# Row maxima of attention from the rounded rows alone, two heads side by side in TensorE

**Profiler page.** How to read it: one execution, slowest core, us unless ns; L and a number is a source line. 1 busy time by engine, 2 the same in 40 slices (tenths; PEclk the granted TensorE clock), 3 DMA queues, 4 the chain that set the end, 5 groups by cost and what they waited for, 6 DMA issues and landing times.

```text
span 210.9 us, 3840 instructions; the slowest of 8 cores (208.3 to 210.9 us)
## 1 busy us (share of the span) xinstructions
PE 203.1 (96%) x1420; PEld 143.7 (68%) x1420; DVE 126.2 (60%) x333; ACT 130.7 (62%) x263; POOL 79.9 (38%) x66
## 2 busy tenths in 40 slices
PE   5989999999999999999999999999999999999994
PEld 1434555565665666566566565469999999988884
DVE  2664878467764766657747602574594296386732
ACT  2079968885865885856758688147666916973200
POOL 8189878495763096441623517000101010110000
PEclk9999999999999999999999999999999999999999
DMA  6999938889499799988200000460598999099202
GB/s 120 235 219 311 255 69 250 193 247 290 176 198 220 202 313 284 236 228 290 104 3 0 0 3 0 145 258 0 107 278 227 272 289 224 3 193 165 44 0 99
DMA packets 7898, 35.58 MB, mean 169 GB/s; under 512 B 1468, under 2 KB 2876, under 8 KB 5704
## 3 DMA queue, kind: packets, MB, share of 16 engines
q1 hardware_dynamic: 6584, 29.58, 49.2%
q0 software_dynamic: 720, 5.24, 12.8%
q10 hardware_dynamic: 576, 0.53, 1.3%
HBM read 28.69 MB, written 0.52 MB: 139 GB/s over the span
## 4 chain that ended last, share of the span: by engine, by line
PE 85%; DMA 5%; POOL 3%; DVE 3%; issue 2%; ACT 1%; SPq 0%; ACTq 0%; POOLq 0%
PE ps_o L1140 18%; PE ps_max L1045 14%; PE ps_max L1269 11%; PE ps_s L1269 11%; PE ps_s L1119 10%; PE ps_o L1286 10%; DMA k_raw<-k 5%; PE ps_o L1102 3%; POOL k_stack L390 3%; PE ps_s L1079 2%; PE ps_m L1054 1%; PE ps_max L1119 1%; PE ps_s L1129 1%; DVE xn L562 1%; PE ps_m L1286 1%
## 5 line engine op out<-in xcount | busy, mean ns | idle before, releaser
L811 DVE TENSOR_REDUCE max_part<-ps_max 128x1 f32<-128x512 f32 (+1 forms) x80 | 49.3, 646 | 19.8 <-PE ps_max L1045 19.2
L727 ACT ACTIVATE probs<-ps_s 128x512 f32<-128x512 f32 (+4 forms) x85 | 41.7, 531 | 21.7 <-PE ps_s L1119 10.5
L1045 PE MATMUL ps_max<-k_stack,q_stack 96*128 96x512 f32 (+2 forms) x112 | 44.6, 424 | 1.0 <-POOL k_stack L390 0.6
L1140 PE MATMUL ps_o<-probs,v_ones 128*33 128x256 f32 (+4 forms) x364 | 42.7, 353 | 0.0
L390 POOL TENSOR_TENSOR k_stack<-k_raw,k_stack 32x512 fp32r<-32x512 f32 (+4 forms) x25 | 31.5, 1276 | 12.9 <-ACT k_stack L610 12.8
L1045 PEld LDWEIGHTS ps_max<-k_stack,q_stack 96*128 96x128 f32 x112 | 20.2, 189 | 17.3 <-issue 7.2
L1119 PE MATMUL ps_s<-q_stack,k_stack 97*128 97x256 f32 (+1 forms) x170 | 28.6, 286 | 0.1
L1140 PEld LDWEIGHTS ps_o<-probs,v_ones 128*33 128x33 f32 (+1 forms) x364 | 17.0, 110 | 16.4 <-issue 3.5
L494 POOL TENSOR_TENSOR w_early_lo<-w_early_raw,w_early_hi 128x512 fp32r<-128x512 f32 x16 | 20.3, 1277 | 19.0 <-ACT w_early_hi L682 19.0
L1119 PEld LDWEIGHTS ps_s<-q_stack,k_stack 97*128 97x128 f32 (+1 forms) x170 | 24.0, 185 | 3.2 <-ACT probs L727 1.5
L682 ACT ACTIVATE w_early_hi<-w_early_raw 128x512 fp32r<-128x512 f32 x32 | 20.1, 627 | 0.8 <-DMA w_early_raw<-w_down 0.8
(11 more groups left out here) (165 smaller groups left out, 400.0 us busy)
## 6 DMA issues: line engine op xcount, KB each, us to landing
k_raw<-k SPq DMA_DIRECT2D x8, 600.8 KB, 9.5
w_early_raw<-w_down SPq DMA_DIRECT2D x4, 1024.0 KB, 12.5
w_early_lo<-w_down POOLq DMA_DIRECT2D x4, 1024.0 KB, 11.2
v_ones<-v SPq DMA_DIRECT2D x4, 858.0 KB, 12.8
k_stack<-kT_hi SPq DMA_DIRECT2D x16, 200.2 KB, 4.7
w_early_raw<-w_gate SPq DMA_DIRECT2D x2, 1024.0 KB, 11.5
w_early_raw<-w_up SPq DMA_DIRECT2D x2, 1024.0 KB, 14.3
kT_raw<-kT SPq DMA_DIRECT2D x2, 801.0 KB, 8.2
```

The costliest lines, as they stand in the source:

```text
L727: act.activation(probs[0:K, e % P_RING, :, q0:SQ], score_bank(u, kt)[0:K, :].rearrange("p (h q) -> p h q", h=2)[:, :, q0:SQ], ACT.Exp, sca ...
L811: dve.tensor_reduce(part, bank[:, 0:w], AX.X, ALU.max).then_inc(max_read, 1)
L1045: pe.matmul(bank[:, 0:w], q_stack[0:3 * HD, 2 * u + hh, P * t:P * t + P], k_stack[0:3 * HD, slot(2 * u + hh), a:a + w], start=True, stop=T ...
L1140: last = pe.matmul(unit_bank(u)[64 * hh:64 * hh + VW, q0:SQ], v_ones[0:K, g % 2, kt, 2 * (u % 2) + hh, 0:VW], probs[0:K, e % P_RING, hh, q ...
```

**Timings so far.**

| | before |
|---|---|
| times of two runs | 212.38 and 230.76 us |
| profiled execution, its own time | 212.67 us |
| its span on the slowest core | 210.9 us (cores 208.3 to 210.9) |
| TensorE matmul busy | 203.1 us (96%) |
| VectorE busy | 126.2 us (60%) |
| ScalarE busy | 130.7 us (62%) |
| GpSimd busy | 79.9 us (38%) |
| DMA engines, mean over the span | 169 GB/s |

**Computes.**

```python
def _mha(q, k, v):                       # q: (4, 512, 512), k = v = ctx: (4, 1601, 512), 16 heads of 32
    scores = einsum('bhqd,bhkd->bhqk', qh, kh) / sqrt(32)
    scores = where(ki <= qi + (1601 - 512), scores, -10000.0)
    return einsum('bhqk,bhkd->bhqd', softmax(scores), vh)   # heads joined again

def _ffn(x):
    h = silu(x @ w_gate) * (x @ w_up)    # (4, 512, 2048)
    return two_largest_of_each_four_by_magnitude(h) @ w_down

x = x + tanh(g_xattn) * _mha(layernorm(x), ctx, ctx)
x = x + tanh(g_ffn) * _ffn(layernorm(x))
```

**Change tried.** For pairs 1 to 7 the maxima are taken from hi·hi alone: 32 rows in place of 96, the even head of a pair on partitions 0 to 31 and the odd head on 32 to 63. The chunks of these pairs are issued by turns from the two heads, and their handing out goes by twos. So that the odd head's partitions 32 to 63 hold the rounded queries, its rounded part and rest change places in the stack of queries. The matmuls wait for the rounded keys alone, and the scores of pairs 1 to 3 for the rests. Pair 0 keeps its 96 rows. The scores for the exponential are computed as before.

```diff
+TWINS = 1
+    def lo_rows(h):
+        return 0 if h // 2 >= TWINS and h % 2 else HD
...
-    CHUNKS_AT = [3, 2, 2, 2, 2, 0, 3]
+    CHUNKS_AT = [4, 2, 2, 2, 2, 0, 2]
+    CHUNKS_SECOND = [4, 4, 2, 2, 2]
+    TWIN_ORDER = [NCH * hh + n for n in range(NCH) for hh in range(2)]
+    def order_of(u):
+        return FIRST_ORDER if u == 0 else TWIN_ORDER if u >= TWINS else list(range(2 * NCH))
-    ALONE_AT = [[1, 1, 1, 1, 2, 2, 1], [2, 2, 2, 2, 1, 0, 0]]
+    ALONE_AT = [[1, 1, 1, 1, 2, 2, 2], [2, 2, 2, 2, 0, 0, 0]]
...
-        hidden_out = att_sb("hidden_out", [P, MASK_W])
+        hidden_out = att_sb("hidden_out", [P, 2, MASK_W])
-        att = att_sb("att", [P, QT, 2, HD])
+        att = xn3[:, :, 0, 0:2, :]
...
-                    for n, part in enumerate((qT_hi, qT_lo, qT_hi)):
+                    for n in range(3):
+                        part = qT_lo if HD * n == lo_rows(HG + j) else qT_hi
...
-                lo = q_stack[HD:2 * HD, h:h + many, :]
-                dve.tensor_tensor(lo, bank[HD:2 * HD, 0:SQ * many].rearrange("p (h q) -> p h q", h=many),
-                                  lo.bitcast(F32), ALU.subtract).then_inc(q_lo_ready, 1)
+                for hh in range(many):
+                    a = lo_rows(h + hh)
+                    lo = q_stack[a:a + HD, h + hh, :]
+                    last = dve.tensor_tensor(lo, bank[a:a + HD, SQ * hh:SQ * hh + SQ], lo.bitcast(F32), ALU.subtract)
+                last.then_inc(q_lo_ready, 1)
...
-                if u < FIRST and (n in (0, 1, 2, NCH - 1) or u == 0):
+                if TWINS <= u < FIRST:
+                    pe.wait_ge(k3_hi_ready, parts_until(u, hh, a + w))
+                elif u < FIRST and (n in (0, 1, 2, NCH - 1) or u == 0):
                     pe.wait_ge(k3_lo_ready, parts_until(u, hh, a + w))
...
-                pe.matmul(bank[:, 0:w], q_stack[0:3 * HD, 2 * u + hh, P * t:P * t + P],
-                          k_stack[0:3 * HD, slot(2 * u + hh), a:a + w], start=True, stop=True).then_inc(max_scored, 1)
+                rows = slice(HD * hh, HD * hh + HD) if u >= TWINS else slice(0, 3 * HD)
+                pe.matmul(bank[:, 0:w], q_stack[rows, 2 * u + hh, P * t:P * t + P],
+                          k_stack[rows, slot(2 * u + hh), a:a + w], start=True, stop=True).then_inc(max_scored, 1)
...
+                if kt == 0 and TWINS <= u < FIRST:
+                    pe.wait_ge(k3_lo_ready, parts_until(u, 1, SK))
...
-                    for pair, i in chunks[:-1]:
+                    for pair, i in chunks[:-2]:
                         score_max(pair, i)
...
-                    for pair, i in chunks[-1:]:
+                    for pair, i in chunks[-2:]:
                         score_max(pair, i)
```

More of the change, by code:

```diff
@@ L105, in build @@
     AHEAD = NCH + M_BANKS
-    ALONE_AT = [[1, 1, 1, 1, 2, 2, 1], [2, 2, 2, 2, 1, 0, 0]]
+    def order_of(u):
+        return FIRST_ORDER if u == 0 else TWIN_ORDER if u >= TWINS else list(range(2 * NCH))
+    ALONE_AT = [[1, 1, 1, 1, 2, 2, 2], [2, 2, 2, 2, 0, 0, 0]]
     ALONE_ROW = (4, JOIN_STEP)
     CHUNKS_ALONE = {}
-    left = [(0, i) for i in FIRST_ORDER[AHEAD:]] + [(1, i) for i in range(2 * NCH)]
+    left = [(0, i) for i in FIRST_ORDER[AHEAD:]] + [(1, i) for i in order_of(1)]
     for hh in range(ALONE):
@@ L115, in build @@
     for u in range(1, PAIRS):
-        left = [(u + 1, i) for i in range(EARLY_CHUNKS if u >= 2 else 0, 2 * NCH)] if u + 1 < PAIRS else []
+        left = [(u + 1, i) for i in order_of(u + 1)[EARLY_CHUNKS if u >= 2 else 0:]] if u + 1 < PAIRS else []
         for step in range(JOIN_STEP):
-            some = CHUNKS_AT[step] if u >= 2 else -(-len(left) // (JOIN_STEP - step))
+            some = (CHUNKS_AT if u >= 2 else CHUNKS_SECOND)[step]
             CHUNKS_OF[u, step], left = left[:some], left[some:]
         assert not left
-        left = [(u + 2, i) for i in range(EARLY_CHUNKS)] if 1 <= u < PAIRS - 2 else []
+        left = [(u + 2, i) for i in order_of(u + 2)[:EARLY_CHUNKS]] if 1 <= u < PAIRS - 2 else []
         for step in range(JOIN_STEP, len(STEPS)):
@@ L350, in chunk_place @@
         def chunk_place(u, i):
-            return FIRST_ORDER.index(i) if u == 0 else 2 * NCH * u + i
+            return 2 * NCH * u + order_of(u).index(i)
         def wait_middle(eng):
@@ L807, in read_max @@
                 if masked:
-                    dve.tensor_tensor_reduce(hidden_out[:, 0:w], bank[:, 0:w], hidden[:, MASK_W - w:], 1.0, -3e38,
+                    dve.tensor_tensor_reduce(hidden_out[:, hh, 0:w], bank[:, 0:w], hidden[:, MASK_W - w:], 1.0, -3e38,
                                              ALU.add, ALU.max, part).then_inc(max_read, 1)
```

**Forecast.** TensorE was taken to bound the kernel where the change acts. From the undisturbed 212.4 us, 10 us of overlap came off and 2 us of waits went on, giving 204.4 us; predicted 204.5 us, range 198.5 to 210.5.

**Effect.** New time over old: 1.158, so slower.

The kernel became slower. Its time is 260.5 us (median of 11 runs, 245.4 to 266.8) beside 213.9 us before (median of 10); the ratio is 1.158, 95% interval 1.147 to 1.169. That ratio counts only each kernel's runs within 1.5% of its fastest, since any of these kernels now and then has a longer one with a lower clock on some cores (235.0 us once for the kernel before, 0.83 to 0.91 on four cores and 1.00 on the others), and for the changed kernel it rests on the two of 245.4 and 247.7 us. The medians alone give 1.22. The profiled execution took 249.9 us, with spans of 228.9 to 248.1 us.

The account below looks back on a forecast made before the run.

Parts of the forecast that it names:

- TensorE bounds the attention: From 60 to 120 us TensorE is busy without a gap; VectorE 13.0 and ScalarE 13.1 of 20 us.
- Side by side, two heads' maxima share their time: Maxima of seven pairs: different row groups save at best 2.0 us a pair, 14 us in all; 10 us counted.
- The value products, at 0.12 us apiece: Value products in the attention: eight of 256 columns take 0.99 us, mean 0.356 us for one, so matmuls overlap.
- Starting and ending a pair of short ones costs something: Paired short maxima: starting and ending them costs something, so only 70% of the 14 us is taken.
- New waits for banks and exponentials: Attention: twins wait some 0.3 us for three banks, TensorE sometimes for ScalarE's exponentials; 2 us given back for both.
- The durations of the kernel before hold for what the change leaves alone: Start, last pair's period and feed-forward part: nothing changes there; the sum starts from the undisturbed 212.4 us.
- The strongest way to the slower side: Maxima keep their old time, some 49 twins each wait 0.1 us: 217 us; slower by over 2% had chance 0.10.

**Why the prediction was wrong.**

The main cause is TensorE's clock. With 32-row maxima the granted clock of the attention fell to 1.2 GHz in long stretches, on every core: 73.6 us of a core's span on average. That cost it 31.6 us, by a straight line through span and time at half clock of 104 records of a core. With the maxima put back to 96 rows in the same new order (by turns from the two heads, handed out by twos) the kernel took 217.6 us at a mean clock of 0.996; with one more matmul ahead of each two heads' maxima, of zeros but over all 128 rows, 230.9 us at 0.995, 30 us less than the change without it. The Trainium skill ("TensorE: Matmul & The Clock Gate", "What's actually happening") says that the clock is set by how busy TensorE has been of late and names the same two levels. The trace agrees on the levels, but from 40 to 60 us the slowest core was at half clock with TensorE busy 20.0 of 20 us, and from 120 to 140 us at full clock with 19.8 busy: the profile's busy share did not foretell the clock here, and the rows in use moved it.

The prediction, step by step:

- *TensorE bounds the attention.* Right. On the changed kernel's slowest core TensorE was busy 97% of the span, VectorE 51% and ScalarE 53%.
- *Side by side, two heads' maxima share their time; 70% of 14 us, 10 us.* The mechanism is real: two heads' maxima of 512 columns, one behind the other (a twin), hold TensorE 0.43 us on different rows and 0.65 us when both heads use the same 32 rows. The size was off: at full clock it is worth 5.0 us (213.1 us of a core's span against 218.1, both by such a straight line). The Trainium skill ("TensorE: Matmul & The Clock Gate", "Measured speedup vs the span model") gives 3.07 times for four row tiles of 512 columns. Here two gain 1.5 times (0.65 over 0.43).
- *The value products, at 0.12 us apiece beside a mean duration of 0.356 us, show that matmuls of two heads overlap.* They did not show it; that the maxima overlap all the same was luck. In the kernel before, the scores, matmuls of 256 columns too but 97 rows by 128 wide with no column groups, hold TensorE as little: 0.12 us apiece (four in 0.48 us, from 85.85 to 86.33), beside a mean duration of 0.286 us. So a duration longer than the time to the next start is no sign of two heads side by side.

```profile
85.85 0.64 PE L1119 MATMUL ps_s<-q_stack,k_stack 97*128 97x256 f32 x4
86.33 0.39 PE L1045 MATMUL ps_max<-k_stack,q_stack 96*128 96x512 f32 x1
```

- *Starting and ending a pair of short ones costs something*, held to be covered by the other 30%. This term, put at 4 us at the most, ate the gain at full clock. Where matmuls of 32 or 64 rows meet those of 97 or 128, TensorE loses 0.09 us, twice in a step. At 96 rows in the new order a period is 14.0 us; with both heads' maxima on the same 64 or the same 32 rows, 15.1 us, 7 to 8 us of a core's span. The weight loads show where a part of it arises: before the change the scores' weights are loaded while the maximum still streams, after it only once the twin is done. The loads of the kernel before (the maximum there runs from 85.52 to the scores' start at 85.85), and then those of the changed one (the twin from 114.16 to 114.59); columns are start us, duration us.

```profile
85.51 0.19 PEld L1045 LDWEIGHTS ps_max<-k_stack,q_stack 96*128 96x128 f32 x1 [0.41 <-DVE max_part L808]
85.62 0.66 PEld L1119 LDWEIGHTS ps_s<-q_stack,k_stack 97*128 97x128 f32 x4
```

```profile
114.16 0.18 PEld L1063 LDWEIGHTS ps_max<-k_stack,q_stack 32*128 32x128 f32 x2 [0.41 <-issue]
114.59 0.53 PEld L1139 LDWEIGHTS ps_s<-q_stack,k_stack 97*128 97x128 f32 x4 [0.25 <-issue]
```

- *New waits for banks and exponentials, 2 us.* About right. The new order with 96 rows costs 1.7% (0.7 to 2.8) in time, some 2 us in the span of an undisturbed core (210.3 to 212.2 against 208.3 to 210.9). A period grows from 13.6 to 14.0 us, and where maxima follow closely TensorE waits 0.17 us for VectorE.
- *The durations of the kernel before hold for what the change leaves alone.* This step failed. It was said of the start, the last pair's period and the feed-forward part, and taken for granted for the rest: every term was taken at full clock. Eight value products, which the change does not touch, take 1.85 us (75.43 to 77.28) in place of 0.99 where the clock is half.
- *The strongest way to the slower side: no overlap, and 0.1 us of waiting per twin, 217 us.* The side was named and the reason was wrong. The overlap came, the waits were small, and that the new order with 96 rows took 217.6 us is a chance likeness. No rival let the clock fall, and nothing in the sum could reach 260.5 us.

So at full clock the change would lengthen a core's span by some 4 us: +2 us for the order, +7 for the stops, -5 for the overlap. On top of that come 32 us on the mean core for the clock, and more on the slowest, which sets the time. What stays open is how much of the clock's fall is the idle rows' and how much the stops'. With the stops unchanged and both heads on the same rows, going from 32 to 64 rows cut the time at half clock from 106 to 48 us. With 32 rows unchanged, going back to the old order, which about doubles the stops, raised it from 106 to 168 us, though that order differs in more than the stops.

**What to carry to other kernels.**

Before matmuls that bound a kernel are made narrower, ask what holds TensorE's clock: a stretch that is busy throughout at full clock can, with fewer rows at work, stay as busy and run at half. Here a matmul of 32 rows between ones of 97 and 128 also forwent the early load of the next weights, so a saving in rows has to be counted together with each change of shape. And compare the granted clock of every core first: of the 37 us by which the slowest core's span grew in the profiled executions (210.9 to 248.1), some 35 are the clock's, by the same straight line, and would have been looked for in waits.

**What was not expected of the hardware.**

- Rows in use moved the clock while TensorE stayed busy: mean clock 0.996 with 96 rows, 0.90 with 64, 0.80 with 32, all in the same order with both heads' maxima on the same rows. From 96 to 64 rows the stops of 0.09 us come in too; from 64 to 32 only the rows differ.
- Putting two 32-row maxima side by side raised the mean clock, from 0.80 to 0.85. Why was not tested.
- 49 extra matmuls of zeros over 128 rows (0.32 us each) kept it at 0.995 and saved 30 us.
- Eight cores with the same program fell and rose at different moments, so the same execution had spans from 228.9 to 248.1 us.
- A change between matmuls of 32 or 64 rows and those of 97 or 128 costs 0.09 us on average; with 96 rows a maximum holds TensorE 0.33 us where one of 32 rows holds it 0.42, and scores between two maxima 0.48 where they take 0.67.
